# Expert layers of a two-layer Perceiver: routed outputs added into x by the gather DMA, shared tiles first, zero fills and semaphore clears rearranged

## The edit

- The rows that are scattered carry, beside the 512 numbers, the token's weights and its slots. A tile reads its rows, VectorE finds each row's own weight (`weigh_rows`), and ScalarE multiplies y by it on the way to the scratch.
- The gathers add into x in the DMA (`compute_op=ALU.add`), one after another for the same token tile; they begin when the last tile that holds tokens is stored. VectorE's adds are gone.
- All 8 shared tiles of C come ahead of the routed ones; the tables of the tiles are made after the first shared tile's work in place of ahead of it.
- The zero fills of the sorted rows, and new ones of the y scratches, are issued in the self-attention's second half.
- Semaphores are cleared by ranges, not one by one.

```diff
-                    for s in layer_sems:
-                        eng.sem_clear(s)
+                    numbers = sorted(s.num for s in layer_sems)
+                    while numbers:
+                        n = next((n for n, v in enumerate(numbers) if v != numbers[0] + n), len(numbers))
+                        eng.sem_clear(range(numbers[0], numbers[0] + n))
+                        numbers = numbers[n:]
...
+        sorted_rows, y_scratch = ([nc.dram_tensor(f"e{layer}_{name}", [routed_tiles(layer) * P, D + extra * (K0, K1)[layer]],
+                                                  F32, kind="Internal").ap() for layer in range(2)]
+                                  for name, extra in (("sorted", 2), ("y_scratch", 0)))
+        s_zeroed = [gather_sem(f"e{layer}_zeroed") for layer in range(2)]
...
+                pool.memset(zeros[:], 0.0)
...
+                    @block.sync
+                    def _(eng):
+                        layer = int(low_rank)
+                        for rows in (sorted_rows[layer], y_scratch[layer]):
+                            wide = rows.rearrange("(j p) d -> p j d", p=P)
+                            eng.dma_start(wide, zeros[:, 0:rows.shape[1]].unsqueeze(1)
+                                          .to_broadcast(wide.shape)).then_inc(s_zeroed[layer], 16)
...
+                self.row = D + 2 * self.choices
+                self.rows = f.take(NT, self.row)
+                self.xn = [self.rows[:, n, 0:D] for n in range(NT)]
+                self.weight = self.rows[:, :, D:D + self.choices].rearrange("p t k -> p k t")
+                self.own_slot = self.rows[:, :, D + self.choices:self.row].rearrange("p t k -> p k t")
...
-                eng.wait_ge(s_zeros, 1)
-                eng.dma_start(plan.sorted.rearrange("(j p) d -> p j d", p=P),
-                              zeros.unsqueeze(1).to_broadcast([P, J, D])).then_inc(plan.s_zeroed, 16)
...
-            tiles = ([("shared", t) for t in range(FIRST_TILES)] + [("routed", j) for j in range(plan.routed)]
-                     + [("shared", t) for t in range(FIRST_TILES, plan.shared)])
+            y_dram = y_scratch[plan.layer]
+
+            tiles = [("shared", t) for t in range(plan.shared)] + [("routed", j) for j in range(plan.routed)]
...
-            def y_rows(m):
-                k, t = divmod(m, NT)
-                pool.indirect_dma_start(yt[m], None, y_dram, bass.IndirectOffsetOnAxis(
-                    ap=plan.slot.bitcast(U32)[:, k, t:t + 1], axis=0)).then_inc(s_got[m // QUARTER], 16)
-
-            def add_rows(eng, which):
-                for m in which:
-                    k, t = divmod(m, NT)
-                    if m % QUARTER == 0:
-                        eng.wait_ge(s_got[m // QUARTER], 16 * QUARTER)
-                    ins = dve.scalar_tensor_tensor(x[:, t, :], yt[m], plan.weight[:, k, t:t + 1], x[:, t, :],
-                                                   ALU.mult, ALU.add)
-                    if m % QUARTER == QUARTER - 1:
-                        sum_links.link(ins)
-
-            late = [m for half in range(2) for k in range(K)
-                    for m in range(k * NT + half * QUARTER, k * NT + (half + 1) * QUARTER)]
+            def y_rows(k, t):
+                pool.indirect_dma_start(x[:, t, :], None, y_dram, bass.IndirectOffsetOnAxis(
+                    ap=plan.slot.bitcast(U32)[:, k, t:t + 1], axis=0), compute_op=ALU.add).then_inc(s_got[t], 16)
...
-                            eng.wait_ge(sum_links.sem, (half + 1) * K)
-                            own = slice(half * QUARTER, (half + 1) * QUARTER)
+                            own = slice(half * NT // 2, (half + 1) * NT // 2)
+                            for t in range(NT)[own]:
+                                eng.wait_ge(s_got[t], 16 * K)
...
-                                ap=plan.slot.bitcast(U32)[:, k, t:t + 1], axis=0), plan.xn[t], None).then_inc(plan.s_scattered, 16)
+                                ap=plan.slot.bitcast(U32)[:, k, t:t + 1], axis=0), plan.rows[:, t, :], None).then_inc(plan.s_scattered, 16)
...
-                    wait_stored(eng)
-                    if not plan.shared:
-                        eng.wait_ge(s_y, U * TILES + U)
-                    for m in late:
-                        y_rows(m)
+                    last = [eng.value_load(plan.stored.bitcast(U32)[0:1, u:u + 1], min_val=16, max_val=16 * J) for u in range(2)]
+                    for u in range(2):
+                        eng.wait_ge(s_stored[u], last[u])
+                        eng.sem_inc(s_began, 1)
+                    if plan.shared:
+                        eng.wait_ge(s_added, plan.shared)
+                    for k in range(K):
+                        for t in range(NT):
+                            if k:
+                                eng.wait_ge(s_got[t], 16 * k)
+                            y_rows(k, t)
...
+                            if j + 2 < plan.routed:
+                                eng.wait_ge(s_weighed, j + 1)
+                                load_rows(j + 2)
...
-                            act.activation(ys[j % 2], banks[:, YB + i % 2, :], ACT.Copy).then_inc(s_kept, 1)
+                            eng.wait_ge(s_weighed, j + 1)
+                            act.activation(ys[j % 2], banks[:, YB + i % 2, :], ACT.Copy,
+                                           scale=plan.slot_weight[:, j:j + 1]).then_inc(s_kept, 1)
...
+                        links.link(dve.reduce_sum(rank[:, 0:1], plan.tiles, AX_X))
+                        for u in range(2):
+                            n = (J + 1 - u) // 2
+                            links.link(dve.tensor_scalar(tile_rank[:, 0:n], plan.numbers[:, u::2], rank[:, 0:1], 16.0,
+                                                         ALU.is_lt, ALU.mult))
+                            links.link(dve.reduce_sum(number[:, u:u + 1], tile_rank[:, 0:n], AX_X))
+                        links.link(dve.tensor_copy(plan.stored.bitcast(U32), number[:, 0:2]))
                         eng.sem_inc(s_tables, 1)
+
+                    def weigh_rows(j):
+                        eng.wait_ge(s_rows[j % 2], 16 * (j // 2 + 1))
+                        if j >= 2:
+                            eng.wait_ge(s_weighed, j - 1)
+                        row = xt[j % 2]
+                        dve.scalar_tensor_tensor(mine[:, j % 2], row[:, D + K:D + 2 * K], plan.number[:, j:j + 1], row[:, D:D + K],
+                                                 ALU.is_equal, ALU.mult).then_inc(s_mine, 1)
+                        eng.wait_ge(s_mine, j + 1)
+                        dve.reduce_sum(plan.slot_weight[:, j:j + 1], mine[:, j % 2], AX_X).then_inc(s_weighed, 1)
...
-                    add_shared(TILES - 1)
-                    if plan.shared:
-                        eng.wait_ge(s_added, plan.shared)
-                    add_rows(eng, late)
+                            if plan.shared and n == 0:
+                                tile_tables(eng)
                     if plan.layer == 0:
                         for t in range(NT):
+                            eng.wait_ge(s_got[t], 16 * K)
                             dve.bn_stats(stats[:, t, :], x[:, t, :])
```

More of the change, by code:

```diff
@@ L87, in take, with routed_tiles @@
         return ap
+def routed_tiles(layer):
+    return ((K0, K1)[layer] * T + (E0, E1)[layer] * (P - 1)) // P
 def build(nc, d, out):
@@ L1013, in _ @@
                         following[0][0](eng)
+                else:
+                    @block.sync
[5 more added lines that the diff above has]
+                                          .to_broadcast(wide.shape)).then_inc(s_zeroed[layer], 16)
                 @block.gpsimd
@@ L1223, in __init__ @@
                 self.layer, self.experts, self.choices = layer, (E0, E1)[layer], (K0, K1)[layer]
-                self.routed = (self.choices * T + self.experts * (P - 1)) // P
+                self.routed = routed_tiles(layer)
                 self.shared = NT if layer == 0 else 0
@@ L1232, in __init__ @@
                 self.first = 1 if self.shared else 0
-                self.ranks = self.experts + 2 * self.first
+                self.ranks = self.experts + self.first
                 self.offsets = U // self.group
@@ L1236, in __init__ @@
                 f = self.area = Area(rest, REST)
-                self.xn = [f.take(D) for _ in range(NT)]
+                self.row = D + 2 * self.choices
[3 more added lines that the diff above has]
+                self.own_slot = self.rows[:, :, D + self.choices:self.row].rearrange("p t k -> p k t")
                 self.staging = [f.take(3 * D) for _ in range(S_)]
                 self.slot = f.take(self.choices, NT)
-                self.weight = f.take(self.choices, NT)
+                self.number, self.slot_weight, self.stored = f.take(self.routed), f.take(self.routed), f.take(2)
                 self.count = f.take(self.routed)
@@ L1250, in __init__ @@
```

(55 more changed lines are left out.)

## The computation

```python
# layer 0: 16 experts, inner width 256, 4 choices, and one shared expert for all tokens
scores = sigmoid(xf @ gate_w.T)            # choices: best 4 within the best 2 of 4 groups
h = silu(einsum('td,eid->tei', xf, w1)) * einsum('td,eid->tei', xf, w3)
y = einsum('tei,edi,te->td', h, w2, comb)  # comb: the scores of the 4 chosen, else 0
z = silu(xf @ ws1.T) * (xf @ ws3.T) @ ws2.T
x = x + y + z
# layer 1: 8 experts, inner width 1024, 2 choices with softmax weights, no shared expert
h12 = einsum('btd,ehd->bteh', x, w12)
hidden = silu(h1) * h2
x = x + sum(total_probs[..., None] * einsum('bteh,edh->bted', hidden, w3), axis=-2)
```

## The kernel as it stood

| what | us |
|---|---|
| time, median of 3 runs | 2127.68 (2122.48 to 2134.79) |
| the profiled execution's own time | 2125.66 |
| its span | 2123.9 |
| TensorE busy | 1743.3 (82%) |
| routed tiles of C on TensorE | from about 541 to 773 |
| gathers of C issued | 779.8 to 820.5 |
| routed tiles of F on TensorE | from about 1658 to 2088.9 |
| gathers of F issued | 2092.1 to 2112.2 |
| zero fill of C's sorted rows | issued at 445.9, landed 37.8 later |
| last operation of C's routing block | ends at 487.8 |

### Its profile

How to read it: one execution, slowest core, us unless ns; L and a number is a source line. 1 busy time by engine, 2 the same in 40 slices (tenths; PEclk the granted TensorE clock), 3 DMA queues, 4 the chain that set the end, 5 groups by cost and what they waited for, 6 DMA issues and landing times. The chain is left out here.

```text
span 2123.9 us, 38357 instructions
## 1 busy us (share of the span) xinstructions
PE 1743.3 (82%) x13882; PEld 1406.2 (66%) x13882; DVE 842.9 (40%) x1659; ACT 595.0 (28%) x1213; POOL 799.3 (38%) x540
## 2 busy tenths in 40 slices
PE   6786898944899981899999999878762799999993
PEld 5444777733688860788888888755552577878782
DVE  4445353546333345133333323345455322323333
ACT  2112241522233312233333333326343211111110
POOL 0003223106488524433333333222103199785502
PEclk8996999977899995999999999977686899999997
DMA  6672001067577535211111111010007355453303
GB/s 238 232 279 85 21 1 60 1 231 298 173 230 240 169 113 159 71 42 31 31 38 30 40 30 40 2 45 7 26 14 281 151 180 187 149 174 111 99 21 128
DMA packets 97164, 236.68 MB, mean 111 GB/s; under 512 B 9712, under 2 KB 26736, under 8 KB 97040
## 3 DMA queue, kind: packets, MB, share of 16 engines
q1 hardware_dynamic: 68768, 172.84, 23.9%
q10 hardware_dynamic: 20592, 36.98, 5.1%
q0 software_dynamic: 7680, 25.17, 3.5%
HBM read 183.58 MB, written 51.38 MB: 111 GB/s over the span
## 5 line engine op out<-in xcount | busy, mean ns | idle before, releaser
L128 PE MATMUL banks<-ra_DE 128*128 128x258 f32 (+2 forms) x912 | 321.6, 353 | 30.1 <-ACT fa_DE L2100 8.4
L129 PE MATMUL banks<-ra_DE 128*128 128x258 f32 (+2 forms) x912 | 312.0, 343 | 0.0
L130 PE MATMUL banks<-ra_DE 128*128 128x258 f32 (+2 forms) x912 | 311.6, 342 | 0.0
L128 PE MATMUL banks<-weights_F,rest_r_F 128*128 x552 | 227.2, 412 | 13.0 <-ACTq L1641 10.4
L128 PEld LDWEIGHTS banks<-ra_DE 128*128 128x128 f32 (+1 forms) x912 | 177.6, 195 | 62.8 <-ACT fa_DE L2100 14.1
L130 PE MATMUL banks<-weights_F,rest_r_F 128*128 x552 | 218.2, 395 | 0.0
L129 PE MATMUL banks<-weights_F,rest_r_F 128*128 x552 | 217.7, 394 | 0.0
L130 PEld LDWEIGHTS banks<-ra_DE 128*128 128x128 f32 (+1 forms) x912 | 178.2, 196 | 19.3
L129 PEld LDWEIGHTS banks<-ra_DE 128*128 128x128 f32 (+1 forms) x912 | 178.5, 196 | 16.1
L1597 POOL TENSOR_TENSOR weights_F<-rest_F,weights_F 128x1536 fp32r<-128x1536 f32 x52 | 181.8, 3496 | 4.2
L2067 POOL TENSOR_TENSOR fa_DE<-fa_DE 128x1028 f32<-128x1028 f32 x32 | 60.8, 1901 | 254.5 <-DVE fa_DE L2163 254.5
(11 more groups left out here) (460 smaller groups left out, 3343.1 us busy)
## 6 DMA issues: line engine op xcount, KB each, us to landing
rest_F<-in_L_units SPq DMA_DIRECT2D x52, 768.0 KB, 4.2
rest_C<-in_L_units SPq DMA_DIRECT2D x30, 768.0 KB, 4.9
fa_DE<-in_ctxT SPq DMA_DIRECT2D x32, 514.0 KB, 4.0
e_sorted<-temps_C SPq DMA_DIRECT2D x1, 12032.0 KB, 37.8
rest_C<-e_sorted ACTq DMA_DIRECT2D x47, 256.0 KB, 3.5
ea_y_scratch<-rest_C ACTq DMA_DIRECT2D x47, 256.0 KB, 3.0
tail_F<-in_L_units SPq DMA_DIRECT2D x12, 768.0 KB, 17.7
fa_AB<-in_ctxT SPq DMA_DIRECT2D x16, 514.0 KB, 9.7
```

Of the source, the lines that this page charges most:

```text
L128: pe.matmul(psum, lh, rh, start=first, stop=False)
L129: pe.matmul(psum, lh, rl, start=False, stop=False)
L130: return pe.matmul(psum, ll, rh, start=False, stop=last)
```

## Timing with the edit

The kernel now needs 2.8% less time.

The changed kernel takes 2067.93 us (median of 4 runs, 2061.27 to 2069.55) against 2129.88 for the kernel before (the three runs above and a fourth, 2122.48 to 2134.79): ratio 0.972, interval 0.9697 to 0.9742. The profiled execution took 2069.55 us, its span is 2067.8.

What follows compares the result with a forecast made beforehand. Where the change acts, waits at the expert stages' ends and the clears were taken as the bound, not TensorE. 31 + 23 + 13 - 2 = 65 off 2127.7 gave about 2062 us, range 2038 to 2088.

Steps and rivals of the forecast that it cites:

- The end of the layer 1 expert stage (F): Kernel's end: gathers run behind three empty tiles, only a store of about 4 us remains after TensorE; minus 31 us.
- The layer 0 expert stage (C): Layer 0 experts: moved shared tiles fill the scatter wait, gathers start near 745, end near 808 against 831; minus 23 us.
- The adding gather at 1.8 us: Gathers of the expert stages: each also reads x, so 1.8 us estimated against 1.25; layer 0's 32 take 58 us.
- the old spacing: Layer 0 experts' tail: with gathers still 1.25 us apart, it would give 15 us more.
- The clears: Three clearing blocks between stages show only waits of 8.9, 8.4 and about 4 us; ranges should save 13 in all.
- The start of the layer 1 experts: Weighing rows and the longer tables at the start of this stage were to cost about 2 us.
- The zero fills: Fills moved into the self-attention: they already hid behind routing, so moving them gains nothing.
- The rival of slow adding gathers: Both expert stages: gathers at 5 us each, layer 0 experts end 75 us later, about 2165 us; slower given 0.03.

## Looking back

### Why the prediction was right, and where a step of it missed

The change was forecast to take 65 us off; it took 62 off in the medians, 2129.9 to 2067.9 us, and 56.1 off between the two profiled spans.

**Main cause.** The gathers of both expert layers no longer wait for the fixed number of tiles, whose last ones hold no tokens: 3 of 23 in layer 1 and 8 of 47 in layer 0, by the last y stored before the first gather. With this early start alone taken back the kernel took 2145.8 us, 1.2% slower than the kernel before on the same chip (2122.5), and its profiled span was 75 us longer than that of the changed kernel: the first gather of layer 0 came 33 us later in its stage (343 us behind its start, not 310), and 43.7 us stood behind the last y of the kernel, not 3.1. So the early start is worth more than the whole gain.

The new gathers and the new order of the tiles take back some of it. With the gathers held, it took 67.2 us from the first of them to the next stage in layer 0 where plain gathers and VectorE's adds had taken 55.3, the end of the kernel was 43.7 us where it had been 34.7, and the four shared tiles moved ahead put the last routed tile of layer 0, and so the first held gather, 7 us later in its stage. A second cause, clear of the first, is the clearing of semaphores by ranges, 17 us. That the adding gather can start early at all is to be read in the code: 24 of the 32 plain gathers of layer 0 and all 16 of layer 1 landed in buffers of the weights that the empty tiles still use, the adding ones land in x. The early start of plain gathers was not tried, and neither was the shared order alone.

**The end of the layer 1 expert stage (F), forecast at minus 31: right.** The forecast took 20 of 23 tiles as holding tokens and a store of some 4 us as all that stays behind TensorE. There are 20, the 16 gathers run from 2016.6 to 2046 us beside a TensorE that is busy all that time, and the time behind the last y fell from 34.7 to 3.1 us.

**The layer 0 expert stage (C), forecast at minus 23: this step missed.** The whole stage gave 14.6 us, 1 to 2 of which belong to the clear behind it. The forecast had the four moved shared tiles fill the whole wait for the scatter at the start, so that the stage's TensorE work ends 17 us sooner. That was already 2 us more than the 15 idle us that it counted there. Counted from the stage's own start the work ended 6 us sooner (342 us for 348), so 11 are missing.

Of these, 6.8 have a cause shown by a run. On VectorE the weighing of the first two tiles' rows (finding each row's own weight) stands ahead of the last shared tile's product, and the rows are only loaded at that tile's silu, so the product comes 3.8 us behind the silu. TensorE waits for 3 us and its granted clock is 0.75 in the 10 us from 535. With the rows loaded one tile sooner the product came 0.4 us behind the silu, the clock stayed at 1.00, and the first routed output came 6.8 us sooner from the stage's start (medians 2062.4 and 2069.1 us). Another 3.4 us are to be seen but were not tested: from the fourth shared tile's silu in the kernel before (76.6 us behind the stage's start) to the eighth's after the change (99.1) it is 22.5 us, where the same four tiles took 19.1 at the stage's end. Three of the four are 5.7 us apart at the start, while VectorE and ScalarE also split weights.

**The adding gather at 1.8 us: right in size.** It is 1.85 us from one to the next where the plain one had 1.27, and 1.25 with the add alone left out, which also ended the layer 0 tail 21 us sooner. Over 32 gathers the 0.6 us are 19 of these 21. They are paid in layer 0, where the gathers outlast the empty tiles, and hidden in layer 1. The forecast also gave the layer 0 tail 15 us more at the old spacing; by its own numbers, 0.55 us for each of 32 gathers, that is 18.

**The clears, forecast at 13: too small.** The forecast counted 21 us of gaps and left 8 of them standing. VectorE's gaps between the stages were 9.2, 4.1 and 8.6 us before and are 0.8, 2.8 and 1.0 with the ranges: 17 us. With the single clears alone put back the kernel took 2085.4 us and the gaps were 9.2, 6.0 and 8.6.

**The start of the layer 1 experts, forecast at plus 2: nearly nothing.** The first output comes 97.2 us after the stage's start before and 97.6 after. The zero fills gain nothing, as forecast: from the start of the layer 0 expert stage to its first scatter it is 45.0 us before and 45.2 after. Twice the bytes are written beside the self-attention, at a DMA share of 0.97 from 367 to 434 us where it was 0.00, and TensorE is as busy there as before (60.5 of the 67 us, and 59.2 before).

**Not forecast: stage F's tiles took 6.4 us longer in the profile.** It lies at the waits for weights between experts: the outputs behind three of them came 20.9, 20.8 and 19.8 us after the one ahead in the kernel before, and 23.4, 23.9 and 21.7 after the change, where most others are 17.8 apart in both. Here are TensorE's first matmul behind one of these waits and the 5 us around it, before and then after (in brackets the wait; behind the five busy times stands the granted clock):

```profile
1791.67 0.50 PE L128 MATMUL banks<-weights_F,rest_r_F 128*128 x1 [2.81 <-ACTq L1641]
1790.00:1795.00 5.00, 3.33 (x15) 2.74 (x16) 0.85 (x2) 0.02 (x1) 4.92 (x3) 1.00 0.50 167
```

```profile
1761.17 0.49 PE L139 MATMUL banks<-weights_F,rest_r_F 128*128 x1 [3.75 <-ACTq L1646]
1760.00:1765.00 5.00, 3.83 (x12) 3.08 (x13) 0.85 (x2) 0.00 (x0) 4.92 (x3) 0.70 0.44 160
```

The wait is 0.9 us longer, and part of the stretch at its end is at the lower clock. In a second execution of the changed kernel this wait was 5.0 us, and the granted clock 0.76 in the 5 us from 1765.5. The slower tiles are not in every execution: six profiled executions with the changed order of work in these tiles spanned 401.6 to 409.3 us from first to last y, and the one of the kernel before 402.9. Why one execution waits longer than another stays open.

**The rival of slow adding gathers did not happen, and was priced too low.** The forecast said that gathers 5 us apart would end layer 0's experts 75 us later and the time would come to about 2165 us. By its own terms, with nothing gained at the kernel's end and 11 us from the clears less the small costs, that is some 2190.

The total was near partly because misses have opposite signs: 10 us too much asked of the layer 0 stage, 4 too little of the clears, 2 charged at the start of the layer 1 experts that were not due, and the layer 1 stage's slower tiles, which are in the first profile but not in every execution. That they nearly cancel is luck.

### What to carry to other kernels

Where work is padded to a fixed bound, let the consumer wait for the last item that holds data, by a count computed on the chip; the padding then runs beside the consumer, provided that the consumer's target buffers are free. A dearer consumer costs nothing where the padding outlasts it (16 gathers in layer 1) and is paid in full where it doesn't (32 in layer 0). When work is moved to fill a wait, look at what each engine's queue holds behind it: here one small operation on data not yet landed, placed ahead of a product, took back 6.8 us until the data was loaded sooner, and placing it behind cost more. Gaps between stages in which no engine shows anything are worth a look at the bookkeeping instructions.

### What the runs showed of the hardware

**A small VectorE operation can last as long as GpSimd's.** In the changed kernel's timeline:

```profile
699.73 3.50 POOL L1593 TENSOR_TENSOR weights_C<-rest_C,weights_C 128x1536 fp32r<-128x1536 f32 x1
...
700.73 2.52 DVE L1757 SCALAR_TENSOR_TENSOR rest_C<-rest_C 128x4 f32<-128x4 f32 x1
...
715.71 0.21 DVE L1757 SCALAR_TENSOR_TENSOR rest_C<-rest_C 128x4 f32<-128x4 f32 x1
```

The same operation takes 0.21 us when GpSimd runs no such operation, and 2.52 when it starts in GpSimd's, ending 0.02 us after it. This holds for all of them in this profile: the 37 that start inside an operation of GpSimd's weight splitting end within 0.1 us of it, and the 33 others take 0.21 or 0.22 us. The Trainium skill, "SBUF — State Buffer", section "Who interferes with whom", states that a VectorE instruction with two inputs in SBUF contends with a GpSimd instruction that reads SBUF, over a port pair that is locked for one of the two at a time. The trace agrees: 2.52 against 0.21 us.

**An indirect gather that adds.** It holds GpSimd for 1.55 us where the plain one of the same 128 rows of 2 KB takes 0.95. It lands at a median of 6.2 us behind its issue in stage C and 6.0 in stage F; with the add alone left out that is 4.9 and 3.8, and in the kernel before it was 3.7 in both. In the stretch from 779 to 809.7 the DMA share is 0.92 at 146 GB/s; with plain gathers in the kernel before it is 0.70 at 203 GB/s from 800 to 810.

**Clearing semaphores.** In the kernel before, the gaps of the three blocks of single clears are 17 us longer than those of the ranges that replace them (21.9 and 4.7 us in all), and the profile shows next to no work of any engine in them.
